# Splitting the activation quantization of a fused transformer layer into four pieces placed among the down-projection's column groups

**Profiler page.** One profiled execution on the slowest core, in us unless ns is written; L12 is line 12 of the kernel. 1 busy time (PEld: TensorE's weight loads), 2 busy tenths in 40 slices (PEclk: granted clock), 3 DMA queues, 4 the chain that ended last, 5 costly groups with the idle time before them and its releaser, 6 DMA issues.

```text
span 8791.3 us, 59029 instructions; the slowest of 8 cores (8681.6 to 8791.3 us)
## 1 busy us (share of the span) xinstructions
PE 4249.9 (48%) x19440; PEld 1846.8 (21%) x19440; DVE 1341.6 (15%) x2270; ACT 751.9 (9%) x656; POOL 144.8 (2%) x266
## 2 busy tenths in 40 slices
PE   0052603352142724720168437578085682466897
PEld 0021301121011312310023112233032231122342
DVE  0000200011000210213301430002600015200010
ACT  0001100111101111100010000100000100001000
POOL 0000000000000000000000000000000000000000
PEclk9996756675576767765589769789597896788999
DMA  9978776878668858764323124332144231342333
GB/s 110 113 153 189 177 175 157 189 162 200 166 166 189 201 144 199 191 160 116 81 96 125 53 64 125 123 106 96 30 121 136 86 135 33 87 143 97 116 118 121
DMA packets 1035284, 1153.54 MB, mean 131 GB/s; under 512 B 586864, under 2 KB 734320, under 8 KB 1027312
## 3 DMA queue, kind: packets, MB, share of 16 engines
q10 hardware_dynamic: 310272, 612.48, 21.0%
q1 hardware_dynamic: 686224, 335.93, 16.2%
q0 software_dynamic: 38496, 201.34, 15.3%
HBM read 906.23 MB, written 301.99 MB: 137 GB/s over the span
## 4 chain that ended last, share of the span: by engine, by line
DMA 38%; issue 15%; PEld 9%; DVE 8%; PE 8%; SPq 8%; ACT 5%; ACTq 3%; PEldq 3%; DVEq 2%; another core or an unknown queue 1%; POOLq 0%; POOL 0%
PEld pb L193 9%; SPq L149 7%; PE pb L838 6%; DMA wdb<-swdT 5%; DMA ph<-swgT 4%; ACTq L156 3%; PEldq L184 2%; ACT ph3b L261 2%; DVE tmpf L689 2%; DMA swg<-ph3b 2%; DMA ph3b<-wd 2%; DMA ph3b<-wg 2%; DMA tstg<-swd 2%; DMA swd<-ph3b 2%; DMA swu<-ph3b 2%
## 5 line engine op out<-in xcount | busy, mean ns | idle before, releaser
L193 PE MATMUL pb<-ph3a,ph 128*128 128x512 bf16 x7680 | 1821.7, 391 | 1092.4 <-DMA ph<-swgT 1009.0
L193 PE MATMUL pb<-ph 128*128 128x512 bf16 x2400 | 600.6, 407 | 2359.5 <-DMA ph<-sxb 859.0
L838 PE MATMUL pb<-wdb,ph 128*128 128x512 bf16 x4096 | 957.6, 383 | 925.1 <-DMA wdb<-swdT 898.9
L193 PEld LDWEIGHTS pb<-ph3a,ph 128*128 128x128 bf16 x7680 | 765.8, 100 | 2074.0 <-issue 1228.3
L193 PEld LDWEIGHTS pb<-ph 128*128 128x128 bf16 x2400 | 245.8, 103 | 2693.0 <-issue 2450.1
L838 PEld LDWEIGHTS pb<-wdb,ph 128*128 128x128 bf16 x4096 | 371.1, 98 | 1511.6 <-issue 1171.6
L193 PE MATMUL pb<-ph,ph 128*128 128x512 bf16 x2400 | 552.3, 383 | 31.2 <-DMA ph<-swo 18.4
L261 ACT ACTIVATE ph3b<-ph3b 128x2048 bf16<-128x2048 bf16 x192 | 367.0, 1911 | 1929.7 <-PE pb L197 343.4
L795 DVE TENSOR_TENSOR ph<-ph,pb 128x512 bf16<-128x512 bf16 x256 | 176.1, 688 | 2279.9 <-PE pb L197 2191.0
L193 PEld LDWEIGHTS pb<-ph,ph 128*128 128x128 bf16 x2400 | 235.4, 99 | 324.0 <-issue 50.2
L689 DVE TENSOR_TENSOR tmpf<-tmpf,wdb 128x512 f32<-128x512 f32 x448 | 279.7, 687 | 8.7 <-issue 0.4
(11 more groups left out here) (64 smaller groups left out, 1485.6 us busy)
## 6 DMA issues: line engine op xcount, KB each, us to landing
ph<-swgT ACTq DMA_DIRECT2D x256, 256.0 KB, 7.7
ph<-swgT SPq DMA_DIRECT2D x256, 256.0 KB, 7.8
ph<-swuT SPq DMA_DIRECT2D x256, 256.0 KB, 8.1
ph<-swuT ACTq DMA_DIRECT2D x256, 256.0 KB, 8.5
wdb<-swdT ACTq DMA_DIRECT2D x512, 128.0 KB, 2.4
wdb<-swdT SPq DMA_DIRECT2D x512, 128.0 KB, 2.4
ph3b<-wg POOLq DMA_DIRECT2D x64, 512.0 KB, 7.4
ph<-swq ACTq DMA_DIRECT2D x32, 1024.0 KB, 15.7
```

The lines of the kernel that those rows point to most:

```text
L193: e.matmul(o, ll, rr, start=a, stop=False, skip_group_check=True))
L838: e.matmul(oo, ll, rr, start=a, stop=b, skip_group_check=True))
```

**Starting point.**

| what | us |
|---|---|
| median of 3 runs | 8859.02 (8810.81 to 8900.94) |
| the profiled execution | 8792.86 |
| its span on the slowest core (1) | 8791.3 |
| spans of all cores | 8681.6 to 8791.3 |
| TensorE busy | 4249.9 (48%) |
| VectorE busy | 1341.6 (15%) |
| ScalarE busy | 751.9 (9%) |
| TensorE's first down matmuls waiting for `wdb` loads, all tiles | 898.9 |
| one residual add of the down phase (L851) | 0.684 |
| one `wdb` load from issue to landing | 2.4 |

**Computes.**

```python
def ffn(x, W_g, W_u, W_d):
    x  = (x - mean(x)) / sqrt(var(x) + 1e-8)
    s  = 127.0 / max(abs(x), axis=-1)
    xq = clip(round(s * x), -128, 127) / s
    g  = silu(xq @ sign(W_g).T)
    u  = xq @ sign(W_u).T
    return (g * u) @ sign(W_d).T
...
x = layernorm(x + attention(x, Wq, Wk, Wv, Wb, Wo))   # stream
x = layernorm(x + ffn(x, W_g, W_u, W_d))              # output
```

**Patch.** The loop over four token blocks in `emit_quant(f)` is taken out: `emit_quant_tb(f, tb)` quantizes one block. For the first tile the four blocks run in a row as before. For the others block `dg` of the next tile is emitted right behind the adds of column group `dg` of the down phase, and the transposing load behind the whole down phase. The scratch is `ph3a[:, 0:2048]` in place of the four `wdb` buffers, so each of the seven bit steps has two instructions of 2048 columns in place of eight of 512, and the waits of the down phase's loads on the quantization are gone.

```diff
-        def emit_quant(f):
+        def emit_quant_tb(f, tb):
             frow = f * TF
-            for tb in range(NTB):
...
+            geb = ph3a[:, 0:2048]
...
+                eps_rms, [ld_ev, self_lnin_free[0], self_tmpf_free[0],
+                          self_geb_gate[0]])
...
-                k.waits("vector", [ev_ab] + wdb_free)
+            k.waits("vector", [ev_ab])
...
             for kbit in (64.0, 32.0, 16.0, 8.0, 4.0, 2.0, 1.0):
-                    for j in range(4):
-                        k.on("vector", lambda e, kb=kbit, j_=j:
-                             e.tensor_scalar(
-                                 wdb[j_][:, :],
-                                 tmpf[:, j_ * 512:(j_ + 1) * 512], kb, kb,
-                                 op0=ALU.is_ge, op1=ALU.mult))
+                k.on("vector", lambda e, kb=kbit: e.tensor_scalar(
+                    geb, tmpf[:, :], kb, kb, op0=ALU.is_ge, op1=ALU.mult))
                 k.drain("vector")
-                    for j in range(4):
-                        k.on("vector", lambda e, j_=j: e.tensor_tensor(
-                            tmpf[:, j_ * 512:(j_ + 1) * 512],
-                            tmpf[:, j_ * 512:(j_ + 1) * 512],
-                            wdb[j_][:, :], op=ALU.subtract))
+                k.on("vector", lambda e: e.tensor_tensor(
+                    tmpf[:, :], tmpf[:, :], geb, op=ALU.subtract))
                 k.drain("vector")
...
             gu_phase(swuT, False, phase_extra=g_done_a)
-            if f + 1 < NTF:
-                next_xq_wr, geb_done = emit_quant(f + 1)
             u_done_v = (sV.h, sV.n)
             u_mm_done = t_quiesce()
             if f + 1 < NTF:
-                next_xq_trr = emit_xq_trr(f + 1, next_xq_wr, [u_mm_done])
+                self_geb_gate[0] = u_mm_done
+                next_xq_wr = []
...
-                    k.waits(qeng, [wdb_free[par4]] +
-                            ([geb_done] if (dg == 0 and fc < 4) else []))
+                    k.waits(qeng, [wdb_free[par4]])
...
                     rot_free[bi] = ev
+                if f + 1 < NTF:
+                    wr, qd = emit_quant_tb(f + 1, dg)
+                    next_xq_wr.append(wr)
+                    next_quant_done = qd
             ln2_ready = (sV.h, sV.n)
             prev_wd_read = ln2_ready
+            if f + 1 < NTF:
+                next_xq_trr = emit_xq_trr(f + 1, next_xq_wr,
+                                          [next_quant_done])
```

More of the change, by code:

```diff
@@ L636, in build @@
         ln2_usage = None
-        def emit_quant(f):
+        def emit_quant_tb(f, tb):
             frow = f * TF
-            xq_wr = []
-            nonlocal_state = {}
-            for tb in range(NTB):
[L643 to L657, removed]
+            geb = ph3a[:, 0:2048]
+            k.waits("gpsimd", stream_done[f] + [self_outst_free[0]])
+            ld_ev = gq.batch([(outst[:, :],
+                               sstream[frow + tb * 128:
+                                       frow + (tb + 1) * 128, :])])
+            ev_nmi, _ = ln_stats(
+                lambda i: outst[:, i * 512:(i + 1) * 512],
+                eps_rms, [ld_ev, self_lnin_free[0], self_tmpf_free[0],
+                          self_geb_gate[0]])
+            k.waits("scalar", [ev_nmi, self_lnin_free[0]])
+            ev_rm = a_inc(lambda e: e.activation(
+                lnin[:, :], outst[:, :], AF.Identity,
+                bias=stats[:, 28:29], scale=stats[:, 26:27]))
+            k.waits("vector", [ev_rm])
+            k.on("vector", lambda e: e.tensor_reduce(
+                stats[:, 29:30], lnin[:, :], axis=AX.X, op=ALU.max,
+                apply_absolute_value=True))
+            k.drain("vector")
+            k.on("vector", lambda e: e.reciprocal(stats[:, 30:31],
+                                                  stats[:, 29:30]))
+            k.drain("vector")
+            k.on("vector", lambda e: e.tensor_scalar_mul(
+                stats[:, 31:32], stats[:, 30:31], 127.0))
+            k.on("vector", lambda e: e.tensor_scalar_mul(
+                stats[:, 32:33], stats[:, 29:30], 1.0 / 127.0))
+            k.drain("vector")
+            ev_qs = v_inc(lambda e: e.tensor_scalar_mul(
+                outst[:, :], lnin[:, :], stats[:, 31:32]))
+            k.waits("scalar", [ev_qs])
+            k.on("scalar", lambda e: e.sign(lnin[:, :], outst[:, :]))
+            ev_ab = a_inc(lambda e: e.activation(tmpf[:, :], outst[:, :],
+                                                 AF.Abs))
+            k.waits("vector", [ev_ab])
+            k.on("vector", lambda e: e.tensor_scalar_add(
+                tmpf[:, :], tmpf[:, :], 0.5))
+            k.drain("vector")
+            k.on("vector", lambda e: e.tensor_copy(outst[:, :], tmpf[:, :]))
+            k.drain("vector")
+            for kbit in (64.0, 32.0, 16.0, 8.0, 4.0, 2.0, 1.0):
+                k.on("vector", lambda e, kb=kbit: e.tensor_scalar(
+                    geb, tmpf[:, :], kb, kb, op0=ALU.is_ge, op1=ALU.mult))
@@ L658, in emit_quant @@
                 k.drain("vector")
-                k.on("vector", lambda e: e.reciprocal(stats[:, 30:31],
-                                                      stats[:, 29:30]))
+                k.on("vector", lambda e: e.tensor_tensor(
+                    tmpf[:, :], tmpf[:, :], geb, op=ALU.subtract))
                 k.drain("vector")
[L662 to L672, removed]
-                k.waits("vector", [ev_ab] + wdb_free)
-                k.on("vector", lambda e: e.tensor_scalar_add(
-                    tmpf[:, :], tmpf[:, :], 0.5))
@@ L676, in emit_quant @@
[L676 to L680, removed]
-                    for j in range(4):
-                        k.on("vector", lambda e, kb=kbit, j_=j:
-                             e.tensor_scalar(
-                                 wdb[j_][:, :],
-                                 tmpf[:, j_ * 512:(j_ + 1) * 512], kb, kb,
-                                 op0=ALU.is_ge, op1=ALU.mult))
-                    k.drain("vector")
-                    for j in range(4):
-                        k.on("vector", lambda e, j_=j: e.tensor_tensor(
-                            tmpf[:, j_ * 512:(j_ + 1) * 512],
-                            tmpf[:, j_ * 512:(j_ + 1) * 512],
-                            wdb[j_][:, :], op=ALU.subtract))
-                    k.drain("vector")
@@ L694, in emit_quant @@
[L694 to L711, removed]
+            k.on("vector", lambda e: e.tensor_tensor(
+                tmpf[:, :], outst[:, :], tmpf[:, :], op=ALU.subtract))
@@ new lines, in emit_quant_tb @@
+            k.drain("vector")
+            k.on("vector", lambda e: e.tensor_scalar_min(
+                tmpf[:, :], tmpf[:, :], 127.0))
+            k.drain("vector")
+            ev_xq = v_inc(lambda e: e.scalar_tensor_tensor(
+                outst[:, :], lnin[:, :], stats[:, 32:33], tmpf[:, :],
+                op0=ALU.mult, op1=ALU.mult))
+            self_lnin_free[0] = ev_xq
+            self_tmpf_free[0] = ev_xq
+            self_outst_free[0] = ev_xq
+            k.waits("gpsimd", [ev_xq])
@@ L713, in emit_xq_trr @@
+            wr = gq.batch([(sxq[frow + tb * 128:frow + (tb + 1) * 128, :],
+                            outst[:, :])])
+            self_outst_free[0] = wr
+            return wr, (sV.h, sV.n)
         def emit_xq_trr(f, xq_wr, extra):
@@ L723, in build @@
         self_tmpf_free = [None]
+        self_geb_gate = [None]
         self_lnin_free[0] = lnin_free
@@ L729, in build @@
             if f == 0:
-                xq_wr0, geb_done = emit_quant(0)
-                ev_xq_trr = emit_xq_trr(0, xq_wr0, [attn_mm])
+                self_geb_gate[0] = attn_mm
+                xq_wr0 = []
+                for tb in range(NTB):
+                    wr, _qd = emit_quant_tb(0, tb)
+                    xq_wr0.append(wr)
+                ev_xq_trr = emit_xq_trr(0, xq_wr0, [attn_mm, _qd])
             stream_ld = [None] * NTB
```

**Estimate beforehand.** The prediction took TensorE's standstill between up and down phase, about 807 us over three tiles, as the removable cost; 267 - 54 - 57 = 156 us a tile, 468 us in all, gave 8390 us, range 8320 to 8460.

**Outcome.** Change in run time: -6.1%.

| | kernel before | changed kernel |
|---|---|---|
| median of 10 runs, us | 8881.34 (8810.81 to 9052.98) | 8375.84 (8245.67 to 8521.69) |
| ratio to the kernel before | 1 | 0.939 (95% interval 0.9307 to 0.9472) |
| core 1, span of the profiled execution, us | 8791.3 | 8226.5 |
| core 1, granted TensorE clock, mean | 0.761 | 0.777 |

The changed kernel is faster; 0.939 x 8881 is 8340 us, some 540 us less.

A forecast was written before the change was run, and what follows sets the result against it.

The forecast's parts named there:

- The step on the gap: Between up and down phase of three tiles: TensorE's 268.9 us standstill goes but for some 2 us.
- the sum: Prediction's saving for each tile: 267 - 54 - 57 = 156 us, 468 us in all.
- The step on the boundaries: Behind each of the first three column groups, ScalarE-queue weight loads held until the block's absolute value: 18 us, 54 a tile.
- The step on the tail: End of the down phase: fourth block has no matmuls above it, LN2 waits for its write; 52 + 5 = 57 us exposed.
- The transposing load: After the down phase: the load, issued for 20.2 us before, hides beneath LN2's 40 us.
- The rival: Three down phases: new stops keep TensorE at half clock, some 200 us longer a tile, about 8990 us; chance of slower 0.01.

**Why the prediction was right.**

The prediction was 8390 us with a range of 8320 to 8460; the median is 8375.84, against 8881.34 before. The main cause of the outcome is the place of the quantization: with the wide instructions and the new scratch alone, in the old place, the kernel took 0.9919 of the time of before, and with the four blocks moved among the down phase's column groups as well 0.939. The steps below are measured on core 1 and, as medians, on all eight cores of the kernel before and cores 0 to 3 of the changed one; core 1 was the slowest core before, so it flatters the gain.

- The step on the gap said that TensorE's stop of 268.9 us between the up and the down phase of three tiles shrinks to about 2 us. It shrank to 1.2 us. From the last multiplication of the up phase to the end of the first column group it took 63.3 us in place of 338.1 on core 1, 275 us less, and 271 less by the medians, where the sum had 267: the first group got shorter as well. It no longer starts at half clock (its first eight matmuls took 0.41 us each, and take 0.23 now), which is worth between 1 and 2 us; on core 1 the short waits for weights within that group also fell, from 6.1 to 2.0 us a tile, for a reason that was not looked for.
- The step on the boundaries put 18 us on each of three boundaries between column groups, because the odd weight loads stand behind the block's ScalarE work on one queue. The cause was right: with the first 24 weight steps of a group all loaded by the sync queue, a group took 69.6 us in place of 82.7 to 84.2, and the longest wait for weights fell from 14.6 to 2.5 us. The size was right too, partly for another reason: a group grew by 17.5 us by the medians (65.4 to 82.9), and by 14.4 on core 1. The stop itself is shorter than the sum, 13.2 us on average, since the sum counted to the end of the absolute value and the queue issued the loads 3.6 us before that instruction ended. What fills the difference is the half clock behind the stop, which the prediction named and did not price, and some 2 us more of short waits for weights. From 5071 to 5075 us the granted clock was 0.50 and ten matmuls took 3.92 us, from 5076 to 5084 us it was 1.00 and 37 took 8.00: about 2 us lost.
- The step on the tail put 57 us on the fourth block, which has no matmuls above it. From the last add of the down phase to the end of the final layer norm (LN2) it took 54.3 us more on core 1 (93.8 less 39.5) and 55.5 more by the medians. Without that block the stage took 45.9 us. The wide instructions, left out of the sum, make a block about 3 us shorter, 49.2 us in place of 52.1.
- The transposing load was forecast to hide beneath LN2, and does: the time from LN2's end to the next tile's first SiLU is 27.6 us against 26.5 (core 1).
- The rival, a clock that stays at half through the down phase and makes the kernel slower, did not come about. The granted clock was 0.59 in the 21 us of a boundary and 1.00 in the 64 us behind it; the whole span's mean rose from 0.761 to 0.777 on core 1.

By the medians a tile gained 271 - 3 x 17.5 - 55.5 = 163 us, where the prediction had 156. Three tiles make 489 us, and the first tile's quantization with the wide instructions 12 more (288.8 to 276.7 us up to the first SiLU): some 500 us, where the forecast had 468. By core 1 alone it is 177 us a tile and 543 in all; its feed-forward stage got shorter by 570 us, and some 24 us of what is left lie in the gate and up phases, whose instructions the change does not touch.

The ratio of 0.939, which goes by the slowest core of each execution, is some 540 us. Applied to the 8859 us from which the forecast started it gives 8319 us, just below the range. So the steps held, and that the median lies only 14 us from the forecast is in part luck.

**What to carry to other kernels.**

A helper stage that kept the matmul engine waiting was worth moving beneath matmuls, where the other engines idled. Its cost there was what its instruction streams blocked, not its length: a block of 49 us beneath a column group cost 14 to 18 us, and 13 to 15 of these went away when the weight loads queued behind its ScalarE instructions were issued by another queue. The loads stood behind the block's waits for VectorE more than behind a busy ScalarE. So before moving work onto an engine, look at which loads that engine's queue issues, and give the next few of them to another queue. The last piece of this split stage had nothing above it and cost nearly its full length, 54 to 56 us with its write, so count it in full. And compare several cores before a difference of a few us is explained: by core 1 alone a boundary seemed 14.4 us long, by the medians it was 17.5.

**What the runs showed of the hardware that was not expected.**

- In the changed kernel a load that stands behind two ScalarE instructions in program order was issued 0.16 us after the first of them began (5068.01 against 5067.85) and 3.6 us before the second ended (5069.67 + 1.89), and so at all nine boundaries.
- A transposing load in 16 parts beside a plain output write of 1 MB did not by itself stretch the wait for that write: 7.68 us in the changed kernel, 7.33 us without it in the kernel before. In the kernel without the fourth block, where the loads of the next tile's stream rows ran beside both, the wait was 14.79 us.
- Four subtractions of 512 columns in a row took VectorE 2.50 us, less than four times the 687 ns of one; one of 2048 columns took 2.29 us.
- TensorE stops of 13 to 14 us left a granted clock of 0.57 to 0.59 in their stretches of 20 and 21 us, yet it did not last: 1.00 and 0.97 in the stretches of the groups that followed.
